# First layer norm over 8 new rows of a strip of 12, the 4 shared rows copied

## What was changed

The norm goes over the 8 new rows of each strip, 2,048 columns in four chunks of 512 that lie 16 columns together in the tiles. The 4 top rows of `x_hi` and `x_lo` are copied on VectorE from their own lower rows (the strip above) once its values are computed. The 21 units are spread 5, 5, 5, 6 over four steps. The first strip of each of the two images has no strip above: its top rows are normed in two chunks, one after the other, and for the second image the strip loop is cut in two around one written-out strip. Edge columns are set to zero once. Projections keep their seven key chunks (`NK`).

```diff
+K_N = [min(N, KT - c * N) for c in range(-(-KT // N))]
+NK = len(K_N)
+NL = IMG // 2 // 32
-STEP_UNITS = 3, 3, 3, 3, 3, 3, 3
+STEP_UNITS = 5, 5, 5, 6
-        LN_XC, LN_VAR = (4, 5, 6, 4, 5, 6, 7), 3
-        MT_BANK, MT_AT = (7, 2), 4
+        LN_XC, LN_VAR = (4, 5, 6, 7), 3
+        MT_BANK, MT_AT = (4, 2), 3
+        def new_rows(t, c):
+            return t.rearrange("p (b r c) -> p b (r c)", r=OWS, c=2)[:, 1 + 32 * c:33 + 32 * c, 2 * HALO:2 * OWS]
+        def halo_of(t, first):
+            return t.rearrange("p (b r c) -> p b (r c)", r=OWS, c=2)[0:C, 1:1 + IMG // 2, 2 * first:2 * (first + HALO)]
...
 # TensorE
-            def ln_center(b, c, after_maxima=True):
-                if 3 <= c < 6:
-                    pe.wait_ge(ln_xn, nth(b, NL, c - 2))
-                elif c == 6 and after_maxima:
-                    pe.wait_ge(nm_done, nth(b - 1, 2, 1))
-                n = LN1_N[c]
-                mm(ps[0:C, LN_XC[c], 0:n], center[:, :], x_in[:, c * N:c * N + n], start=True, stop=True)\
+            def ln_center(b, c):
+                mm(ps[0:C, LN_XC[c], :], center[:, :], new_rows(x_in[:, :], c), start=True, stop=True)\
                     .then_inc(ln_xc, 1)
+            def ln_top_rows(k):
+                for n in range(2 * k, 2 * k + 2):
+                    pe.wait_ge(fr_lo, n)
+                    mm(ps[0:C, LN_XC[0], :], center[:, :], top_rows(x_in[:, :], n % 2), start=True, stop=True)\
+                        .then_inc(fr_xc, 1)
+                    pe.wait_ge(fr_sq, n + 1)
+                    mm(ps[0:C, LN_VAR, :], mean[:, :], sq[:, 0, :], start=True, stop=True).then_inc(fr_var, 1)
+                pe.wait_ge(fr_lo, 2 * k + 2)
...
+            with nc.Fori(0, FRESH - 2, engines=[mybir.EngineType.PE], hint_back_edge=True) as i:
+                strip(i)
+            strip(FRESH - 2, fresh=True)
+            with nc.Fori(FRESH - 1, STRIPS - 1, engines=[mybir.EngineType.PE], hint_back_edge=True) as i:
+                strip(i)
 # ScalarE
-                    copy(x_hi[0:C, c * N:c * N + n], xn[:, c % 2, 0:n]).then_inc(ln_hi, 1)
+                    if c == 0 and not fresh:
+                        act.wait_ge(halo_hi, nth(b, 1, -skipped))
+                    copy(new_rows(x_hi[0:C, :], c), by_column(xn[:, c % 2, :], 16)).then_inc(ln_hi, 1)
 # VectorE
+            def halo(a):
+                dve.wait_ge(v_psum, nth(a, VC, VC))
+                for t, done in ((x_hi, halo_hi), (x_lo, halo_lo)):
+                    nc.vector.tensor_copy(halo_of(t[:, :], 0), halo_of(t[:, :], WS)).then_inc(done, 1)
...
-            def max_ln1(a):
+            def max_ln1(a, fresh=False):
+                if fresh:
+                    ln_top_rows(1)
+                else:
+                    halo(a)
                 for u in step_units(0):
                     pair_max(a, u)
 # GpSimd
-                    tt(x_lo[0:C, c * N:c * N + n], xn[:, c % 2, 0:n], x_hi[0:C, c * N:c * N + n],
+                    tt(new_rows(x_lo[0:C, :], c), by_column(xn[:, c % 2, :], 16), new_rows(x_hi[0:C, :], c),
                        ALU.subtract).then_inc(ln_lo, 1)
```

More of the change, by code:

```diff
@@ L50 @@
 VG = 34
-LN1_N = [min(N, KT - c * N) for c in range(-(-KT // N))]
-NL = len(LN1_N)
+K_N = [min(N, KT - c * N) for c in range(-(-KT // N))]
+NK = len(K_N)
+NL = IMG // 2 // 32
+HALO = OWS - WS
 NQ = TOK // N
-NP = NQ + NL + 2 * NQ
+NP = NQ + NK + 2 * NQ
 PAIRS = NW // 2
@@ L66 @@
 MF = 11
+FRESH = IMG // WS
 NF = 2 * NQ + VC + MF
@@ L171, in metaformer @@
             sem, ("ln_xc", "ln_sq", "ln_var", "ln_log", "ln_rstd", "ln_xn", "ln_hi", "ln_lo"))
+        halo_hi, halo_lo = map(sem, ("halo_hi", "halo_lo"))
+        fr_xc, fr_sq, fr_var, fr_log, fr_rstd, fr_xn, fr_hi, fr_lo = map(
+            sem, ("fr_xc", "fr_sq", "fr_var", "fr_log", "fr_rstd", "fr_xn", "fr_hi", "fr_lo"))
         pj_psum, pj_hi, pj_lo = map(sem, ("pj_psum", "pj_hi", "pj_lo"))
@@ L200, in metaformer, with top_rows, by_column @@
         res_out = x_res[0:C, :].rearrange("c (g k w t) -> c g w k t", g=2, w=2, t=64)
+        def new_rows(t, c):
+            return t.rearrange("p (b r c) -> p b (r c)", r=OWS, c=2)[:, 1 + 32 * c:33 + 32 * c, 2 * HALO:2 * OWS]
+        def top_rows(t, c):
+            return t.rearrange("p (b r c) -> p b (r c)", r=OWS, c=2)[:, 1 + 64 * c:65 + 64 * c, 0:2 * HALO]
+        def halo_of(t, first):
+            return t.rearrange("p (b r c) -> p b (r c)", r=OWS, c=2)[0:C, 1:1 + IMG // 2, 2 * first:2 * (first + HALO)]
+        def by_column(t, n):
+            return t.rearrange("p (b n) -> p b n", n=n)
         def unit_bank(u):
@@ L208, in proj_bank @@
         def proj_bank(c):
-            return PROJ_BANKS[c % 8] if c < NQ + NL else V_BANK[(c - NQ - NL) % 2]
+            return PROJ_BANKS[c % 8] if c < NQ + NK else V_BANK[(c - NQ - NK) % 2]
         def chunk_in(bank):
-            return max(c for c in range(NQ + NL) if proj_bank(c) == bank)
+            return max(c for c in range(NQ + NK) if proj_bank(c) == bank)
         N_LOADS = 15
@@ L249, in _ @@
                 sp.dma_start(dst, src).then_inc(w_loaded, 16)
-            for c in range(NL):
-                cols = slice(c * N, c * N + LN1_N[c])
+            for c in range(NK):
+                cols = slice(c * N, c * N + K_N[c])
                 sp.dma_start(x_in[0:C, cols], x_strips[0, :, cols]).then_inc(x_loaded, 16)
@@ L261, in stack_parts @@
                     for done, chunks, width, lands in (
-                            (k_stacked, NL, DH, ((k_hi, k_stack, 0), (k_hi, k_stack, 16), (k_lo, k_stack, 32))),
-                            (q_stacked, NL + NQ, DH, ((q_hi, q_stack, 0), (q_lo, q_stack, 16), (q_hi, q_stack, 32))),
-                            (lh_stacked, NL + 2 * NQ, OWS, ((lh_hi, q_stack, R_LH), (lh_lo, q_stack, R_LH + OWS))),
+                            (k_stacked, NK, DH, ((k_hi, k_stack, 0), (k_hi, k_stack, 16), (k_lo, k_stack, 32))),
+                            (q_stacked, NK + NQ, DH, ((q_hi, q_stack, 0), (q_lo, q_stack, 16), (q_hi, q_stack, 32))),
+                            (lh_stacked, NK + 2 * NQ, OWS, ((lh_hi, q_stack, R_LH), (lh_lo, q_stack, R_LH + OWS))),
                             (lw_stacked, NP, DH, ((lw_hi, q_stack, R_LW), (lw_lo, q_stack, R_LW + DH)))):
@@ L365, in ln_variance @@
                     pe.wait_ge(ln_log, nth(b, NL, c))
-                n = LN1_N[c]
-                mm(ps[0:C, LN_VAR, 0:n], mean[:, :], sq[:, c % 2, 0:n], start=True, stop=True).then_inc(ln_var, 1)
+                mm(ps[0:C, LN_VAR, :], mean[:, :], sq[:, c % 2, :], start=True, stop=True).then_inc(ln_var, 1)
+            def ln_top_rows(k):
[6 more added lines that the diff above has]
+                pe.wait_ge(fr_lo, 2 * k + 2)
             def ln1_first():
-                pe.wait_ge(x_loaded, 16 * NL)
+                pe.wait_ge(x_loaded, 16 * NK)
+                ln_top_rows(0)
                 for t in range(NL + 1):
                     if t < NL:
-                        ln_center(0, t, after_maxima=False)
+                        ln_center(0, t)
                     if t >= 1:
@@ L389, in proj_chunk @@
                     pe.wait_ge(pv_out, nth(a - 1, QUADS, QUADS))
-                elif c in (NQ + NL, NQ + NL + 1):
+                elif c in (NQ + NK, NQ + NK + 1):
                     pe.wait_ge(pj_lo, nth(a, NP, chunk_in(proj_bank(c)) + 1))
-                elif c > NQ + NL:
+                elif c > NQ + NK:
                     pe.wait_ge(pj_lo, nth(a, NP, c - 1))
@@ L396, in proj_chunk @@
                 b = proj_bank(c)
-                if c < NL:
-                    o, n = c * N, LN1_N[c]
+                if c < NK:
+                    o, n = c * N, K_N[c]
                     last = three(ps[0:C, b, 0:n], wqkv_hi[:, 1, :], wqkv_lo[:, 1, :],
                                  x_hi[:, o:o + n], x_lo[:, o:o + n])
-                elif c < NQ + NL:
-                    pairs = slice(32 * (c - NL), 32 * (c - NL) + 32)
+                elif c < NQ + NK:
+                    pairs = slice(32 * (c - NK), 32 * (c - NK) + 32)
                     last = three(ps[0:C, b, :], wqkv_hi[:, 0, :], wqkv_lo[:, 0, :], xh_q[:, pairs], xl_q[:, pairs])
-                elif c < 2 * NQ + NL:
+                elif c < 2 * NQ + NK:
                     for k in range(2):
-                        r = 2 * (c - NQ - NL) + k
+                        r = 2 * (c - NQ - NK) + k
                         last = three(ps[0:H * OWS, b, 256 * k:256 * k + 256], wlh_hi[:, r, :], wlh_lo[:, r, :],
@@ L409, in proj_chunk @@
                 else:
-                    par, yc = divmod(c - 2 * NQ - NL, 2)
+                    par, yc = divmod(c - 2 * NQ - NK, 2)
                     for k in range(4):
@@ L449, in filler @@
                 if k < 2 * NQ:
-                    proj_chunk(a, NQ + NL + k)
+                    proj_chunk(a, NQ + NK + k)
                 elif k < 2 * NQ + VC:
@@ L479, in transpose_maxima, with max_ln1 @@
```

(137 more changed lines are left out.)

## What the kernel has to compute

```python
# x: (2, 96, 256, 256) f32
x = x + conv_ref(_ln_c(x), qkv_w, qkv_b, proj_w, proj_b, rel_h, rel_w)   # halo attention
t = tokens(x)
t = t + ffn_ref(_ln_t(t), W1, b1, W2, b2)                # 96 -> 384 -> 96, fp8 products, fp16 sums

def _ln_c(v, eps=1e-6):                                  # over the 96 channels of each pixel
    m = mean(v, axis=1); s = var(v, axis=1)
    return (v - m) / sqrt(s + eps)
# conv_ref: queries in windows of 8x8, keys and values in the 12x12 around each, 6 heads of 16,
# relative position terms by row and by column, softmax, output projection
```

## Where the time went without the edit

| what | value |
|---|---|
| median of 3 runs | 6960.72 us (6950.01 to 6964.14) |
| profiled execution: time, span | 6963.08 us, 6961.3 us |
| busy: PE, DVE, ACT, POOL | 84%, 79%, 61%, 33% |
| chain that ended last: PE, issue, DVE, POOL, ACT | 42%, 20%, 14%, 13%, 9% |
| granted clock in 2156 to 2183 us (the stage) | 0.87 |
| mean of one: centring matmul (two a chunk), variance matmul (two a chunk) | 606 ns, 576 ns |
| mean of one: logarithm, exponential, unit reduction, remainder | 650, 598, 601, 1040 ns |

### Its profile

How to read it: one execution, slowest core, us unless ns; L and a number is a source line. 1 busy time by engine, 2 the same in 40 slices (tenths; PEclk the granted TensorE clock), 3 DMA queues, 4 the chain that set the end, 5 groups by cost and what they waited for, 6 DMA issues and landing times.

```text
span 6961.3 us, 237219 instructions
## 1 busy us (share of the span) xinstructions
PE 5833.5 (84%) x93708; PEld 3652.7 (52%) x93708; DVE 5478.2 (79%) x9148; ACT 4233.5 (61%) x6766; POOL 2289.8 (33%) x1995
## 2 busy tenths in 40 slices
PE   5888888888888888888888888888888888888887
PEld 3554554555545555555455455554554555545544
DVE  6787787787877877877778788778787887787877
ACT  4666666666665666666666666666566666666665
POOL 1233233342332323423323234233233342332333
PEclk9999999999999999899999999999999999999999
DMA  3433433434334344343343443433433434334332
GB/s 74 77 63 70 72 65 71 71 64 77 63 71 71 64 73 70 65 74 64 72 72 65 71 72 64 77 62 72 72 65 70 73 63 77 64 71 71 66 69 48
DMA packets 333997, 478.86 MB, mean 69 GB/s; under 512 B 85672, under 2 KB 246009, under 8 KB 327074
## 3 DMA queue, kind: packets, MB, share of 16 engines
q1 hardware_dynamic: 333218, 466.18, 37.5%
HBM read 133.62 MB, written 50.33 MB: 26 GB/s over the span
## 4 chain that ended last, share of the span: by engine, by line
PE 42%; issue 20%; DVE 14%; POOL 13%; ACT 9%; SPq 1%; POOLq 0%; DVEq 0%; DMA 0%; ACTq 0%
PE ps L337 17%; POOL x_lo L1103 6%; DVE arena L991 5%; PE ps L598 5%; PE ps L618 3%; PE ps L547 3%; ACT v_left L801 3%; POOL arena L1111 2%; POOL y_sb L1123 2%; PE ps L541 2%; POOL z L1119 2%; DVE mx L968 2%; PE ps L628 2%; PE ps L472 2%; PE ps L609 2%
## 5 line engine op out<-in xcount | busy, mean ns | idle before, releaser
L968 DVE TENSOR_REDUCE mx<-ps 128x3 f32<-128x432 f32 x2048 | 1162.7, 601 | 368.3 <-PE ps L472 356.4
L1119 POOL TENSOR_TENSOR z<-y,bq 96x512 f16<-96x512 f16 x256 | 280.9, 1097 | 3488.5 <-ACT y L873 3488.5
L1111 POOL TENSOR_TENSOR arena<-arena 128x448 f16<-128x448 f32 (+1 forms) x1024 | 1215.3, 1209 | 389.5 <-ACT arena L822 387.5
L822 ACT ACTIVATE arena<-ps 128x1152 f32<-128x1152 f32 (+1 forms) x1024 | 942.0, 968 | 605.3 <-PE ps L517 592.8
L991 DVE TENSOR_TENSOR arena<-arena 128x704 f16<-128x704 f32 (+1 forms) x1024 | 1159.3, 1175 | 142.5 <-ACT arena L822 138.8
L796 ACT CAST arena<-ps 96x512 f16<-96x512 f32 (+2 forms) x1216 | 725.2, 602 | 860.1 <-PE ps L337 823.4
L946 DVE TENSOR_TENSOR arena<-ps,arena 96x512 f16<-96x512 f32 (+2 forms) x1216 | 785.3, 671 | 406.1 <-ACT arena L796 405.3
L472 PEld LDWEIGHTS ps<-k_stack,q_stack 106*64 106x64 f16 x12288 | 435.0, 114 | 1113.3 <-DVE mx L968 578.2
L472 PE MATMUL ps<-k_stack,q_stack 106*64 106x144 f16 x12288 | 705.4, 242 | 220.3 <-DVE v_left L951 173.7
L758 ACT ACTIVATE lnv<-ps,eps 96x512 f32<-96x512 f32 (+1 forms) x711 | 462.5, 650 | 473.7 <-PE ps L618 281.8
L1103 POOL TENSOR_TENSOR x_lo<-xn,x_hi 96x512 f16<-96x512 f32 (+1 forms) x455 | 468.3, 1040 | 758.6 <-ACT x_hi L783 758.6
(11 more groups left out here) (117 smaller groups left out, 12065.0 us busy)
## 6 DMA issues: line engine op xcount, KB each, us to landing
q_stack<-arena SPq DMA_DIRECT2D x1920, 64.0 KB, 2.5
k_stack<-arena SPq DMA_DIRECT2D x1152, 99.0 KB, 4.2
x_in<-in_x_strips SPq DMA_DIRECT2D x390, 192.0 KB, 2.4
x_res<-in_x_queries SPq DMA_DIRECT2D x64, 768.0 KB, 5.8
y_strips<-y_sb SPq DMA_DIRECT2D x256, 192.0 KB, 2.1
q_stack<-arena SPq DMA_DIRECT2D x768, 48.0 KB
x_in<-in_x_strips SPq DMA_DIRECT2D x65, 36.0 KB, 2.2
k_stack<-in_k_const SPq DMA_DIRECT2D x6, 371.2 KB, 7.1
```

Source lines behind the costliest of these rows:

```text
L822: activation(p32[q % NPS][:, cols].rearrange("p (b n) -> p b n", b=len(banks)), ps[:, banks[0]:banks[0] + len(banks), 0:H * 64], ACT.Exp). ...
L968: nc.vector.tensor_reduce(mx[g][:, 0:H * MP[g]].rearrange("p (g b h j) -> p g b h j", b=2, h=3, j=jg) [:, k // jg, half, :, k % jg], ps[:, ...
L1111: tt(p_lo[q % NPS][:, cols], p32[q % NPS][:, cols], hi[:, cols], ALU.subtract)\
```

## On the chip

Run time went up by 3.2%.

The changed kernel takes 7191.1 us (median of 4 runs, 7166.25 to 7192.6) against 6962.43 us before in the same comparison: ratio 1.032, 95% interval 1.0292 to 1.0349. It is slower by 229 us; 6,725 us was predicted. The profiled execution took 7192.6 us, with a span of 7190.8 us.

The account below looks back on a forecast made before the run. The last stage was to turn from TensorE-bound to VectorE-bound, 18.1 us against 22.7; 4.2 us taken in 63 strips gives 265 us less, against 25 us of fixed cost: 6,720 us. Predicted 6,725 us, range 6,640 to 6,840.

Parts of the forecast that it names:

- save 4.2 us in each strip: Last stage of each strip: 4.6 us less by the sum, 4.2 us taken in 63 strips, 265 us less in all.
- TensorE's norm work shrinks by 1,120 of 3,168 columns: Layer norm in a strip's last stage: seven chunks become four, 1,120 of 3,168 columns leave every step, all 21 units stay.
- VectorE's work is 14.3 us plus 1.3 us of halo copies: Last stage: 21 x 0.55 + 4 x 0.69 = 14.3 us, plus two halo copies at 0.65 us each.
- 2.5 us of waits remain in the stage: Last stage: 2.5 us of waits kept, mostly before the first variance, behind five units and not three.
- half the gain lost to waits between units: Likelier miss, in the last stage: waits between units take half the gain, giving 6,850 us; no chance of its own given.
- TensorE has about 15 us, so VectorE becomes the bound: Last stage: with about 15 us of TensorE work, the stage turns from bound by TensorE to bound by VectorE.
- the sum: Last stage after the change: 14.3 + 1.3 + 2.5 = 18.1 us, against 22.7 us before.
- The stage was 22.7 us before: Last stage before the change, from the feed-forward part's last cast (2161.36) to the last reduction (2184.04): 22.7 us.
- The next attention starts with the last units, so nearly all counts: End of strip: next attention starts behind the last logarithm and last units, so nearly all of the 4.6 us counts.
- 25 us of fixed cost for the top rows and the cut loop: Two serial top-row passes, 13 us each, less some 6 us of shorter first norm, plus a few for cut loops.
- The halo copies could hold the stage: Strongest slower case: strided copies and writes hold VectorE at stage head, 6 us above a strip's gain: 7,050 us; slower 0.04.

## Looking back

### Why the prediction was wrong

The change was forecast to save 4.2 us in each strip and saved none: the kernel went from 6962 to 7191 us, where 6725 was forecast. Two things that the forecast did not have made it slower. **The main cause is the order of the row-maximum units**: five of them, in place of three, stand in TensorE's program ahead of the last feed-forward output and the first variance of the norm. With the units spread 3, 6, 6, 6 and nothing else changed the kernel took 6995 us (ratio 1.0046 to the kernel before, against 1.032). The second cause is **where TensorE's loop heads fell in its code**: with them placed at the start of a 16 KB piece the changed kernel took 7085 us (1.0166); with both, 6858 us (0.9834). The two take 333 us of the 466 by which the forecast missed. Most of the other 133 us is the length of the stage before, read too long by 1.7 us in each of 63 strips. Means over the steady strips of each trace, in us:

| kernel | last cast to first score matmul | from there to first value matmul | period of a strip |
|---|---|---|---|
| before | 19.3 | 5.6 | 107.1 |
| changed, first loop | 21.1 | 5.8 | 109.2 |
| changed, second loop | 24.1 | 5.1 | 111.6 |
| changed, heads placed | 21.1 | 5.0 | 108.4 |
| changed, heads placed, units 3, 6, 6, 6 | 17.7 | 5.0 | 105.0 |

The score matmuls open the next attention, and the value matmuls follow on GpSimd's share of the work on the scores. The rest of a strip is 82.2 to 82.4 us in every row, so what the change did lies in the first two columns. Step by step:

- *TensorE's norm work shrinks by 1,120 of 3,168 columns.* Right: PE is busy 99 us less.
- *VectorE's work is 14.3 us plus 1.3 us of halo copies.* The copies took 2.3 us a strip ((81.1 + 65.4) / 63). One takes 0.41 us when GpSimd rests and 1.26 to 1.40 us when it works. One cut to 8 elements still took 1.0 us beside GpSimd's work and 0.15 us otherwise, and it ended 0.02 to 0.03 us behind GpSimd's instruction. So what they add is mostly a wait for GpSimd's instruction. The Trainium skill, "SBUF — State Buffer", section "SBUF: two separate sides", says that a VectorE operation in a two-port mode and a GpSimd operation hold a shared port pair exclusively, the later one blocking fully. The trace agrees in that the short copy waited to the end of GpSimd's instruction; which port is held is not seen here.
- *2.5 us of waits remain in the stage, mostly before the first variance, now behind five units.* This is the step that failed. VectorE idled 5.7 us there on average, against 5.5 before. The units write to three banks, so the fourth could not start until VectorE, behind its cast and the halo copies, had reduced the first: TensorE stood up to 3.2 us, then worked through output, centring and variance while VectorE waited 3.0 to 4.5 us (1.4 to 2.6 before). The two engines took turns. The text named the five units and still gave them no price. Its likelier way to miss, half the gain lost to waits between units (6,850 us), had the right kind of loss, but the waits took all of the gain. With three units ahead and the heads placed the idle time was 2.2 us and the stage 18.1 us; as changed it was 21.6.
- *TensorE has about 15 us, so VectorE becomes the bound.* Not borne out. The 18.1 us agree with the sum to the tenth, but in part by luck: with three units ahead and the copies cut, VectorE was busy 14.7 us in the stage in place of 15.9, and the stage was 18.1 us all the same, with 3.4 us of waits in place of 2.2.
- *The stage was 22.7 us before.* A mis-sized term. I read it in one strip, and that was among the longest: the mean of 63 is 21.0 us and the commonest value 20.5. In that strip TensorE's granted clock was 0.50 from 2158 to 2164 us; in the 6.5 us behind the last cast it was 0.97 on average. Even with a stage of 18.1 us a strip could win some 2.9 us, not 4.6.
- *The next attention starts with the last units, so nearly all counts.* Wrong, in two ways. First, before the change the first score matmul ran 1.8 us ahead of the last reduction (2182.28 against 2184.04), and the stage was measured to that reduction. In the best version the stage to the last reduction is 2.9 us shorter, but the score matmuls start only 1.6 us sooner. Second, TensorE jumps back to the head of its loop there. In the second loop it stood 3.5 to 4.0 us before the first score matmul, where before it stood 0.7 us; in the first loop it stood 1.8 us on average before the nineteenth (before the change 1.1 us, for the last reduction). With the heads placed the gap was 0.6 us and 106 us came back. Moving the loop head of the kernel before to slot 239 of a piece alone made that kernel 2.5% slower, so this needs no change in the work. The Trainium skill, "Runtime: NRT & Kernel Launch", section "Instruction fetch mechanics", says that a taken branch out of the current window forces a fetch of the target page and stalls. The packets of the instruction queue agree with a wait for code: one starts 2.5 to 3.0 us ahead of the instruction that runs on.
- *25 us of fixed cost for the top rows and the cut loop.* Near: 11.0 us before the first attention and 17.6 us in the written-out strip, 29 in all.
- *The halo copies could hold the stage, at 6 us a strip more than a strip gains: 7,050 us.* Right in place and too large in size: with five units ahead they cost 2.2 us a strip (137 us in all, 7085 against 6948), with three ahead nothing that can be measured (0.9834 with them, 0.9847 without). The sum does not come out either: 6 us in 63 strips are 378 us above the kernel before, while 7,050 us is about 1 us a strip above it plus the fixed 25.

In the first loop the stall of 1.8 us was worth only 0.7 us a strip. It fell behind eighteen score matmuls, and ScalarE, VectorE and GpSimd worked on their scores while TensorE stood. The value matmuls, which wait for GpSimd, came 5.8 us behind the first score matmul in place of 5.0. In the second loop the stall stood ahead of all scores and counted whole: 24.1 us in place of 21.1.

Left open: how the price of the order divides between the taking of turns and TensorE's clock. In the 6.5 us behind the last cast the granted clock was 0.65 on average in the changed kernel, 0.97 before and 0.96 with three units ahead and the heads placed. No run separates the two. Nor is it shown why the kernel before, with its loop head at slot 239, lost 2.8 us a strip, when its way from the first score to the first value matmul grew by 1.5 us (5.6 to 7.2).

### What to carry to other kernels

When work leaves a stage and what stays is spread over fewer steps, walk both engines' programs past the first buffers: a run of units longer than the number of banks can turn two overlapping engines into two that take turns. Where a loop's code is fetched anew in every pass (here 769 packets of code for 64 strips), a change of code length ahead of the loop or in it can move the places where the code breaks into pieces. Look for "issue" gaps right behind the jump, and pin the head before judging the change. Take the length of a stage from many strips, and measure it to what the next stage waits for, not to the last instruction.

### What the runs showed of the hardware

- TensorE went on 2.5 to 3.0 us after a packet of the instruction queue had started (1249.37 to 1251.88 and 4104.47 to 4107.50 us in the changed kernel, 1243.58 to 1246.45 in the kernel before with its head at slot 239). At slot 239 the stall came behind six matmuls and seven weight loads, about where the piece ends; that the heads of the changed kernel lay near the end of a piece too is inferred from where they stalled. Such kernels also fetched about one piece more in a strip: 828 and 832 packets of 16.4 KB against 769 and 770.
- A VectorE fp16 copy of 8 elements took 0.15 us alone and 1.0 us when GpSimd was at work; 1,024 elements took 0.41 and 1.26 to 1.40 us. The wait was about 0.9 us for both sizes.
- In one strip of the changed kernel TensorE stood from 1226.76 to 1229.97 us. Its granted clock, 1.00 before, was 0.50 (1.2 GHz) when it went on, until 1236.4: the fp32 centring pair took 1.91 us in place of 1.10. The mean granted clock of the kernel fell from 0.93 to 0.89.
